# A graph network on one core: 16-bit register tables in rows of their own, and a last layer that opens with three chunks

## The chip, the cores and the metric

The kernel runs on one core of a Trainium2 chip. The metric is device time in microseconds (us): 929.83 us is the median of 3 runs (929.37 to 930.28).

## What is computed

3125 nodes with 256 features, 50000 edges sorted by destination. Cut to what matters:

```
deg  = count of edges into a node + 1;  dinv = deg ** -0.5
conv(h, W, b) = agg(dinv[src]*dinv[dst] * (h @ W)[src] over edges into dst) + dinv**2 * (h @ W) + b
y  = conv(relu(conv(relu(conv(x, W1, b1)), W2, b2)), W3, b3)
x1 = layernorm(x + y)
hn = x1 @ W_neigh;  sparse = hn where it is among the 32 largest of its row, else 0
x2 = x1 @ W_self + sum(sparse[src] over edges into dst) / max(number of edges, 1)
out = layernorm(x1 + x2)
```

## The kernel before

**First stage: the adjacency matrix.** The sum over edges is made a matrix product with a dense matrix of edge counts, `AT` (fp16, in SBUF, 25 source tiles of 125 nodes by 3160 destinations). It is counted by 548 steps. A step takes 128 edges of one window of 20 destinations: a one-hot of the source's place in its tile (`lohot`, line 742 on VectorE for even steps, line 520 on GpSimd for odd ones) and a one-hot of source tile and destination (`keyhot`, line 744 on VectorE) are multiplied on TensorE (line 1053) and add into the PSUM bank of the window. Both one-hots live in rings of `RING` = 8, so step s is built once step s - 8 has been multiplied (`s_cnt`). ScalarE copies each pair of finished windows to `AT` (line 583) and zeroes the banks again (line 588), which frees them (`s_free`).

Three engines need numbers that are only known at run time, and load them from SBUF into their registers, at most `LOADS` = 32 values in one instruction (TENSOR_LOAD):

- TensorE, line 1045: the bank of each step, `bank_at`, int32, in a tile of its own. 17 loads of 32 and one of 4. It stands in TensorE's queue ahead of the step's matmul.
- SyncE, line 385: for each 4 steps (`GATE`) the count of freed windows that they need, `gate_at`, 16-bit unsigned, from byte 0 of row 0 of the tile `DG`. 4 loads of 32 and one of 10. SyncE waits for that count and then raises `s_go` (line 390), on which TensorE waits.
- ScalarE, line 578: for each pair of windows the count of steps that ends it, `ends_at`, 16-bit unsigned, 552 bytes behind the begin of `DG`. Loads of 32, 32 and 15.

In the compiled program `DG` begins at byte 216640 of its partition and `bank_at` at byte 223648, both multiples of 16; 552 is not one.

**Layers.** The 25 tiles are worked in `NC` = 7 chunks: chunk 0 has tiles 1 to 4, chunk 1 has tile 0, and each later one has 4 tiles. `chunks` writes out steps 0, 1 and 2 and loops over the rest, two a turn, with k = 3 and 4. Layers 1 and 2 are two of the convolutions. In layer 3, `aggregate` gives the third, VectorE normalises to x1 (`normalise`: evacuate at line 916, statistics at 923 and 928, then line 910 with GpSimd's `rstd`), TensorE transposes x1 (`transpose_x1`, line 1187) and multiplies it with the two weights (`self_and_neighbour`, line 1199), and VectorE finds the 32 largest (lines 981 and 987). GpSimd makes the low part of the sparse rows (line 556, `s_pl`). `tile_work` spreads transposes and products of the chunk before over the source groups q of `aggregate`, from q = `at` on.

**Layer 4** is the last aggregation, with `agg_group` (line 1087) and eight more matmuls a chunk with `minus16` that take the self-loop out again (line 1110). Source group 6 is the last chunk's tiles, whose top-32 is still being made when the layer begins. So chunks 0 and 1 first take groups 0 to 5 (with `tile_work` of layer 3's last chunk in between, at q = 1, 2 and 3 of chunk 0), then group 6, for which `aggregate` waits for `s_ph` and `s_pl`. Chunks 2 to 6 follow, two tiles at a time, over all groups. A chunk k has banks 2 * ((21 + k) % 2) and the next: chunk 0 banks 2 and 3, chunk 1 bank 0, chunk 2 banks 2 and 3 again, chunk 3 banks 0 and 1. Each waits by `s_aev` until VectorE has evacuated what was there. `s_used` counts finished groups. SyncE stores each normalised pair and then loads the residual rows (`base`) of the chunk after next into the same ring slots (`load_ring`, line 431).

Of the kernel before, what the change touches and what calls it, by code (L numbers as in the profile page):

```python
# [25 lines left out]
I32 = mybir.dt.int32  # L26
# [6 lines left out]
D = 256  # L33
# [51 lines left out]
    return range(max(0, p * PS - NW + 1) // 128, min(GK - 1, ((p + 1) * PS - 1) // 128) + 1)  # L85


def chunk(i):

    if isinstance(i, int) and i < 2:  # L90
        return (1, CT) if i == 0 else (0, 1)
    return CT * i - (CT - 1), CT
# [9 lines left out]
def pairs(nt):  # L102

    return [(j, min(j + 2, nt)) for j in range(0, nt, 2)]


def pairs_before(i):

    if isinstance(i, int) and i < 2:
        return 2 * i  # L110
    return 2 * i - 1
# [5 lines left out]
def gnn(nc, x, src, dst, w1, b1, w2, b2, w3, b3, wself, wneigh, out):  # L117
    def sb(name, shape, dt):
        return nc.alloc_sbuf_tensor(name, shape, dt).ap()
# [14 lines left out]
    S = SX[:, 0:XS0].bitcast(F32)  # L134
    X = SX[:, XS0:XS0 + NT * 2 * D]
    Xf = SX[:, XS0:].bitcast(F32).rearrange("p (t d) -> p t d", d=D)
    W = sb("W", [128, HB, 2 * D], F32)
    W3 = sb("W3", [128, HB, D], F32)
    W1p = sb("W1p", [128, HB, 2, D], F16)
# [10 lines left out]
    deg, dinv, sdeg, rdeg, rneigh = (tabs[0:TR, i, :] for i in range(5))  # L150
    rdeg1 = tabs[0:TR, 6, :]
    mhalf = tabs[0:TR, 5, :]
    bank_at = sb("bank_at", [1, NS], I32)
    lohot = sb("lohot", [128, RING, 128], F16)
    stats = sb("stats", [128, CT, 6], F32)
    mv = sb("mv", [128, CT, 2], F32)
# [25 lines left out]
    o += 4 * NS  # L182
    assert o <= XS0, o
    NGATE = NS // GATE
    gate_at = DG[0:1, 0:NGATE].bitcast(U16)[:, 0:NGATE]
    ends_at = DG[0:1, NGATE:NGATE + NW // 2].bitcast(U16)[:, 0:NW // 2]


    o = 0
# [158 lines left out]
    with nc.Block() as block:  # L348
# [329 lines left out]
        def _(dve):  # L678
# [221 lines left out]
            def normalise(i, k, before, bank, scale, ready, apart=False):  # L900


                t0, nt = chunk(i)
                base = done[0]

                def finish(h, a, b):
                    dve.wait_ge(s_rs, before + h + 1)
                    dve.wait_ge(s_mv, before + h + 1)
                    for j in range(a, b):
                        dve.tensor_scalar(ring_tile(k, j), ring_tile(k, j), mv[0:TR, j, 0:1], rstd[0:TR, j:j + 1],  # L910
                                          ALU.subtract, ALU.mult).then_inc(s_ln, 1)

                for h, (a, b) in enumerate(pairs(nt)):
                    ready(h)
                    for j in range(a, b):
                        last = dve.scalar_tensor_tensor(ring_tile(k, j),  # L916
                                                        P[0:TR, bank + j // 2, (j % 2) * D:(j % 2 + 1) * D],
                                                        scale[:, bass.ds(t0 + j, 1)], ring_tile(k, j),
                                                        ALU.mult, ALU.add)
                    last.then_inc(s_aev, 1)  # L920
                    dve.wait_ge(s_aev, before + h + 1)
                    for j in range(a, b):
                        last = dve.bn_stats(stats[0:TR, j, :], ring_tile(k, j))
                    last.then_inc(s_v, 1)
                    dve.wait_ge(s_v, base + before + h + 1)
                    dve.nop(nofuse=True)
                    for j in range(a, b):
                        last = dve.bn_aggr(mv[0:TR, j, :], stats[0:TR, j, :])  # L928
                    last.then_inc(s_mv, 1)
                    if apart:  # L930
                        finish(h, a, b)
                if not apart:
                    for h, (a, b) in enumerate(pairs(nt)):
                        finish(h, a, b)
# [61 lines left out]
            def layer4(i, k):  # L996
                def ready(h):

                    if k < 2:
                        dve.wait_ge(s_used, 3 * NC * NC + 2 * NC - 1 + k)  # L1000
                    else:
                        dve.wait_ge(s_used, 3 * NC * NC + 2 * NC * (i - 1) + NC * (h + 1))

                dve.wait_ge(s_xr[k % 2], len(ROWS) * (16 * (4 - k % 2) + 8 * (i + 2 - k % 2)))
                normalise(i, k, PAIRS + pairs_before(i), 2 * ((3 * NC + k) % 2), rneigh, ready, k >= 2)

            chunks(dve, layer4)

# [1 line left out]
        def _(pe):  # L1010
# [53 lines left out]
                    last.then_inc(s_dcol, 1)  # L1064
            pe.wait_ge(s_loops, 1)

            def agg_group(k, l, t0, tiles, tile, n, first, final):

                nt = tiles[1]
                for u in range(n):  # L1070
                    t = tile + u
                    if l < 2:
                        rhs = AT[0:TR, bass.ds(t * AC + t0 * TR, nt * TR)]
                        for h in range(2):
                            for a in range(2):
                                lhs = X[0:TR, bass.ds(t * 2 * D + a * D + h * 128, 128)]
                                last = pe.matmul(P[:, 2 * (k % 2) + h, 0:nt * TR], lhs, rhs,  # L1077
                                                 start=first and u == 0 and a == 0,
                                                 stop=final and u == n - 1 and a == 1)
                    else:  # L1080
                        for j in range(*tiles):
                            lhs = AT[0:TR, bass.ds(t * AC + (t0 + j) * TR, TR)]
                            for a in range(2):
                                rhs = X[0:TR, bass.ds(t * 2 * D + a * D, D)]


                                last = pe.matmul(P[0:TR, 2 * (k % 2) + j // 2, (j % 2) * D:(j % 2 + 1) * D],  # L1087
                                                 lhs, rhs, start=first and u == 0 and a == 0 and j % 2 == 0,
                                                 stop=final and u == n - 1 and a == 1
                                                 and (j % 2 == 1 or j == nt - 1))  # L1090
                return last

            def aggregate(i, k, l, between, groups=range(NC), tiles=None):

                t0, nt = chunk(i)
                tiles = tiles or (0, nt)
                kk = NC * l + k
                for q in groups:
                    if k == 0 and l == 0:
                        pe.wait_ge(s_x1, 4 * q + 1)  # L1100
                    elif k == 0 and q == NC - 1:
                        pe.wait_ge(s_ph, NT * l)
                        pe.wait_ge(s_pl, NT * l)
                    elif k == 0:
                        pe.wait_ge(s_re[q], PER * l)
                    if l == 3 and q == NC - 1:

                        for j in range(*tiles):
                            for a in range(2):
                                pe.matmul(P[0:TR, 2 * (kk % 2) + j // 2, (j % 2) * D:(j % 2 + 1) * D],  # L1110
                                          minus16[0:TR, :], X[0:TR, bass.ds((t0 + j) * 2 * D + a * D, D)],
                                          start=False, stop=False)
                    last = agg_group(kk, l, t0, tiles, 0 if q == 0 else 4 * q - 3, 1 if q == 0 else CT,
                                     q == 0, q == NC - 1)
                    last.then_inc(s_used, 1)
                    between(q)
# [87 lines left out]
            def tile_work(i, k, q, at=2):  # L1204

                nt = chunk(i)[1]
                if q == at:
                    for j in range(min(nt, 2)):
                        transpose_x1(i, k, j)
                if q == at + 1:  # L1210
                    for j in range(min(nt, 2)):
                        self_and_neighbour(i, k, j)
                    for j in range(2, nt):
                        transpose_x1(i, k, j)
                if q == at + 2:
                    for j in range(2, nt):
                        self_and_neighbour(i, k, j)
# [16 lines left out]
            def layer4(i, k):  # L1234
                if k == 0:

                    pe.wait_ge(s_aev, pairs_before(NC - 1))
                    aggregate(0, 0, 3, lambda q: tile_work(NC - 1, 4, q, 1), range(NC - 1))
                    pe.wait_ge(s_aev, PAIRS)
                    aggregate(1, 1, 3, lambda q: None, range(NC - 1))  # L1240
                    aggregate(0, 0, 3, lambda q: None, [NC - 1])
                    aggregate(1, 1, 3, lambda q: None, [NC - 1])
                elif k > 1:

                    for h, tiles in enumerate(pairs(CT)):
                        pe.wait_ge(s_aev, PAIRS + (h + 1 if k == 2 else pairs_before(i - 1)))
                        aggregate(i, k, 3, lambda q: None, tiles=tiles)

            chunks(pe, lambda i, k: layer12(i, k, 0))
# [23 lines left out]
```

## Time and profile before

| what | value |
|---|---|
| median of 3 runs | 929.83 us |
| the profiled execution: device time | 929.7 us |
| its span in the trace | 927.9 us |
| TensorE busy | 819.3 us (88%) |
| TensorE weight loads busy | 542.0 us (58%) |
| VectorE busy | 487.2 us (53%) |
| GpSimd busy | 275.5 us (30%) |
| ScalarE busy | 216.0 us (23%) |

The span is what the trace covers; the device time of the same execution is 1.8 us longer. Times in rows are from the span's start. Instructions of a sequencer, such as a register load, are not counted as busy; they appear with a q behind the engine's name (SPq, ACTq, PEldq).

### The profile page before, as it was taken

How to read it: one execution, taken by the hardware profiler on the slowest of the kernel's cores; microseconds unless marked ns; L12 is line 12 of the kernel's file. 1: busy time of each engine (PE TensorE's matmuls, PEld its weight loads, DVE VectorE, ACT ScalarE, POOL GpSimd, SP SyncE). 2: the span in 40 equal slices, each digit the busy share in tenths (PEclk: the TensorE clock that was granted, in tenths of full speed). 3: DMA queues.
4: the chain of work that ended last, by engine and by line, in shares of the span. 5: the costliest groups of instructions: out<-in, count | busy, mean ns of one | idle time of the engine just before them, and what ended most of it. 6: DMA issues, size and time to landing. Idle time of an engine off the chain costs nothing.

```text
span 927.9 us, 16212 instructions
## 1 busy us (share of the span) xinstructions
PE 819.3 (88%) x5180; PEld 542.0 (58%) x5180; DVE 487.2 (53%) x1650; ACT 216.0 (23%) x315; POOL 275.5 (30%) x377
## 2 busy tenths in 40 slices
PE   3577777657669999999999999999999998999997
PEld 1222222222225654555565555798899987999996
DVE  7699999879774222212221122236778666622222
ACT  0025567789781010111000000001111111000000
POOL 2599999879750000000000000021321121110000
PEclk9989888889679999999999999999999999999999
DMA  7100000000000100014010002311222143131110
GB/s 181 26 1 1 1 1 1 10 1 6 4 26 1 28 1 23 22 50 111 1 28 1 23 23 72 89 28 45 63 65 57 36 110 101 41 83 50 51 45 22
DMA packets 38034, 35.49 MB, mean 38 GB/s; under 512 B 3856, under 2 KB 37900, under 8 KB 37975
## 3 DMA queue, kind: packets, MB, share of 16 engines
q1 hardware_dynamic: 37615, 34.25, 14.1%
q10 hardware_dynamic: 360, 0.47, 0.4%
q8 instruction: 35, 0.57, 0.3%
q14 instruction: 24, 0.20, 0.1%
HBM read 19.77 MB, written 14.46 MB: 37 GB/s over the span
## 4 chain that ended last, share of the span: by engine, by line
PE 61%; DVE 18%; ACT 10%; issue 5%; SPq 2%; ACTq 2%; POOL 1%; DVEq 1%; DMA 0%; POOLq 0%
PE P L1077 29%; PE P L1087 21%; DVE SX L744 9%; ACT AT L583 4%; ACT P L588 4%; PE P L1149 4%; DVE lohot L742 3%; PE P L1053 3%; PE P L1199 2%; PE P L1132 2%; SPq L385 1%; DVE SX L987 1%; DVE B L981 1%; ACTq L578 1%; POOL SX L556 1%
## 5 line engine op out<-in xcount | busy, mean ns | idle before, releaser
L1087 PE MATMUL P<-SX,AT 125*125 125x256 f16 x2500 | 280.3, 274 | 0.0
L1087 PEld LDWEIGHTS P<-SX,AT 125*125 (+1 forms) x2500 | 275.7, 137 | 1.5 <-DVE SX L916 0.2
L1077 PE MATMUL P<-AT,SX 125*128 (+2 forms) x1400 | 272.4, 354 | 0.0
L1053 PE MATMUL P<-SX,lohot 128*128 128x500 f16 x548 | 168.4, 438 | 71.6 <-DVE SX L744 41.1
L520 POOL TENSOR_SCALAR lohot<-SX 128x125 f16<-128x125 f16 x274 | 211.6, 788 | 45.9 <-PE P L1053 33.4
L1077 PEld LDWEIGHTS P<-AT,SX 125*128 125x128 f16 x1400 | 128.4, 98 | 136.9 <-issue 3.2
L744 DVE TENSOR_SCALAR SX<-SX 128x500 f16<-128x500 f16 x548 | 184.6, 377 | 0.0
L1053 PEld LDWEIGHTS P<-SX,lohot 128*128 128x128 f16 x548 | 59.6, 109 | 180.1 <-issue 158.5
L540 POOL TENSOR_TENSOR SX<-SX,B 125x1024 f32<-125x1024 f32 (+1 forms) x7 | 14.8, 2117 | 354.5 <-DMA SX<-in_x 354.5
L583 ACT ACTIVATE AT<-P 128x1000 f16<-128x1000 f32 x79 | 78.2, 994 | 90.1 <-PE P L1053 90.0
L848 DVE SCALAR_TENSOR_TENSOR SX<-P,tabs,SX 125x256 f16<-125x256 f32 (+1 forms) x50 | 20.9, 478 | 129.4 <-ACT SX L620 129.4
L742 DVE TENSOR_SCALAR lohot<-SX 128x125 f16<-128x125 f16 x274 | 74.3, 271 | 23.9 <-PE P L1053 21.7
L588 ACT ACTIVATE P<-zero 128x1000 f32<-128x1000 f32 x75 | 75.5, 1007 | 7.2 <-ACT AT L583 0.4
L620 ACT ACTIVATE SX<-P,tabs 125x256 f16<-125x256 f32 (+1 forms) x50 | 19.8, 474 | 242.2 <-PE P L1149 242.2
L916 DVE SCALAR_TENSOR_TENSOR SX<-P,tabs,SX 125x256 f32<-125x256 f32 x50 | 21.9, 476 | 84.6 <-PE P L1087 79.8
L858 DVE TENSOR_SCALAR SX<-P 128x1000 f16<-128x1000 f32 (+1 forms) x14 | 15.2, 1089 | 68.8 <-PE P L1077 42.1
L556 POOL TENSOR_TENSOR SX<-SX 125x256 f16<-125x256 f32 x25 | 16.2, 669 | 113.4 <-ACT SX L661 113.4
L532 POOL TENSOR_SCALAR rstd<-mv 125x2 f32<-125x2 f32 (+1 forms) x26 | 5.8, 221 | 126.1 <-DVE mv L928 126.1
L981 DVE MAX8 B<-SX 125x8 f32<-125x256 f32 x100 | 37.5, 415 | 9.7 <-ACT SX L646 9.3
L987 DVE MATCH_REPLACE8 SX<-B,SX 125x256 f32<-125x256 f32 x100 | 40.2, 410 | 0.2 <-issue 0.2
L1199 PE MATMUL P<-W,DG 128*125 128x512 f16 x150 | 34.6, 379 | 1.0 <-DVE DG L957 1.0
L867 DVE TENSOR_TENSOR SX<-P,SX 128x1000 f16<-128x1000 f32 (+1 forms) x7 | 7.6, 1087 | 51.2 <-ACT SX L611 51.2
(117 smaller groups left out, 390.2 us busy)
## 6 DMA issues: line engine op xcount, KB each, us to landing
SX<-xparts SPq DMA_DIRECT2D x15, 448.0 KB
SX<-in_x SPq DMA_DIRECT2D x12, 448.0 KB
xparts<-SX SPq DMA_DIRECT2D x10, 448.0 KB
base<-SX SPq DMA_DIRECT2D x25, 112.0 KB
SX<-base SPq DMA_DIRECT2D x6, 448.0 KB
out<-SX SPq DMA_DIRECT2D x12, 224.0 KB
xparts<-SX SPq DMA_DIRECT2D x23, 112.0 KB
SX<-xparts SPq DMA_DIRECT2D x15, 52.0 KB
```

Of the source, the lines that this page charges most:

```text
L520: pool.tensor_scalar(lohot[:, s % RING, 0:TR], iota_lo[:, 0:TR], steptab[:, 1, s:s + 1], None, ALU.is_equal).then_inc(s_plo, 1)
L583: act.activation(ATt[:, :, 2 * WIN * j:2 * WIN * (j + 1)].rearrange("p t (b c) -> p b t c", b=2), P[:, b:b + 2, 0:KEYS].rearrange("p b (t ...
L588: act.activation(P[:, b:b + 2, 0:KEYS], zero32[:, :].unsqueeze(2).broadcast_to([128, 2, KEYS]), ACT.Copy).then_inc(s_free, 2)
L742: dve.tensor_scalar(lohot[:, s % RING, 0:TR], iota_lo[:, 0:TR], steptab[:, 1, s:s + 1], None, ALU.is_equal)
L744: dve.tensor_scalar(keyhot[:, s % RING, :], iota_key, steptab[:, 0, s:s + 1], None, ALU.is_equal).then_inc(s_hots, 1)
L981: dve.max(top8[0:TR, v, r, :], row).then_inc(s_topk, 1)
L987: dve.match_replace(neigh_left[v], top8[0:TR, v, r, :], row, GONE).then_inc(s_topk, 1)
L1053: pe.matmul(Pf[:, bass.ds(bank[s % LOADS], KEYS)], lohot[:, s % RING, :], keyhot[:, s % RING, :], start=False, stop=True, skip_group_check ...
L1077: last = pe.matmul(P[:, 2 * (k % 2) + h, 0:nt * TR], lhs, rhs, start=first and u == 0 and a == 0, stop=final and u == n - 1 and a == 1)
L1087: last = pe.matmul(P[0:TR, 2 * (k % 2) + j // 2, (j % 2) * D:(j % 2 + 1) * D], lhs, rhs, start=first and u == 0 and a == 0 and j % 2 == 0, ...
L1149: last = pe.matmul(P[0:TR, 6 + j // 2, (j % 2) * D:(j % 2 + 1) * D], hT[:, a, kt, j * TR:(j + 1) * TR], w, start=kt == 0 and (a, b) == PRO ...
L1199: last = pe.matmul(P[0:TR, 6 + slot2(k, j), :], x1T[:, slot2(k, j), a, h, :], W4p[h][b], start=h == 0 and (a, b) == PRODUCTS[0], stop=h == ...
```

## The change

The three tables move to a new tile `rows`, all unsigned 16-bit, each beginning at a multiple of 8 values, which is 16 bytes. `bank_at` goes from int32 to 16-bit. In layer 4 chunk 2 joins chunks 0 and 1: its groups 0 to 5 come ahead of the wait for the last chunk's rows, its group 6 behind those of chunks 0 and 1. For that it has banks 4 and 5. The last chunk's `tile_work` begins at q = 2 in place of 1. Chunk 3 waits, as it did, until chunks 0 and 1 are evacuated.

```diff
+def rows16(n):
+    return -(-n // 8) * 8
...
+    rows = sb("rows", [1, rows16(NS) + rows16(NS // GATE) + rows16(NW // 2)], U16)
...
-    bank_at = sb("bank_at", [1, NS], I32)
...
-    gate_at = DG[0:1, 0:NGATE].bitcast(U16)[:, 0:NGATE]
-    ends_at = DG[0:1, NGATE:NGATE + NW // 2].bitcast(U16)[:, 0:NW // 2]
+    bank_at = rows[:, 0:NS]
+    gate_at = rows[:, rows16(NS):rows16(NS) + NGATE]
+    ends_at = rows[:, rows16(NS) + rows16(NGATE):rows16(NS) + rows16(NGATE) + NW // 2]
...
-                    if k < 2:
-                        dve.wait_ge(s_used, 3 * NC * NC + 2 * NC - 1 + k)
+                    if k < 3:
+                        dve.wait_ge(s_used, 3 * NC * NC + 4 * (NC - 1) + 1 + k + h * (k == 2))
...
-                normalise(i, k, PAIRS + pairs_before(i), 2 * ((3 * NC + k) % 2), rneigh, ready, k >= 2)
+                normalise(i, k, PAIRS + pairs_before(i), 4 if k == 2 else 2 * ((3 * NC + k) % 2), rneigh, ready, k >= 2)
...
+            def bank_of(k, l):
+                return 4 if l == 3 and k == 3 * NC + 2 else 2 * (k % 2)
...
-                    aggregate(0, 0, 3, lambda q: tile_work(NC - 1, 4, q, 1), range(NC - 1))
+                    aggregate(0, 0, 3, lambda q: tile_work(NC - 1, 4, q, 2), range(NC - 1))
                     pe.wait_ge(s_aev, PAIRS)
                     aggregate(1, 1, 3, lambda q: None, range(NC - 1))
+                    for tiles in pairs(CT):
+                        aggregate(2, 2, 3, lambda q: None, range(NC - 1), tiles)
                     aggregate(0, 0, 3, lambda q: None, [NC - 1])
                     aggregate(1, 1, 3, lambda q: None, [NC - 1])
-                elif k > 1:
-
-                    for h, tiles in enumerate(pairs(CT)):
-                        pe.wait_ge(s_aev, PAIRS + (h + 1 if k == 2 else pairs_before(i - 1)))
+                    for tiles in pairs(CT):
+                        aggregate(2, 2, 3, lambda q: None, [NC - 1], tiles)
+                elif k > 2:
+
+                    for tiles in pairs(CT):
+                        pe.wait_ge(s_aev, PAIRS + pairs_before(i - 1))
                         aggregate(i, k, 3, lambda q: None, tiles=tiles)
```

`agg_group` and `aggregate` take their bank from `bank_of`.

## Rows read from the trace of the kernel before

**Rows 1.** Windows: stretch, its length, busy us of each engine, clock, DMA, GB/s
```profile
60.00:140.00 80.00, 60.57 (x198) 20.98 (x197) 78.42 (x298) 43.21 (x44) 76.87 (x100) 0.88 0.00 1
...
190.00:265.00 75.00, 52.23 (x171) 18.55 (x172) 61.89 (x234) 64.28 (x67) 60.08 (x78) 0.82 0.02 3
...
300.00:600.00 300.00, 300.00 (x1713) 163.77 (x1711) 65.68 (x130) 23.52 (x52) 0.00 (x0) 1.00 0.14 36
```
**Rows 2.** Register loads by source line: count, ns min/median/max, first and last start
```profile
L385 SPq TENSOR_LOAD <-DG x5: 2055/6454/6651, 24.4 to 245.7; - x5
...
L578 ACTq TENSOR_LOAD <-DG x3: 3356/6686/6881, 24.4 to 236.1; - x3
...
L1045 PEldq TENSOR_LOAD <-bank_at x18: 333/2130/2324, 24.5 to 262.4; - x18
```
**Rows 3.** Chain that ended last, the loads on it: start, us, what
```profile
24.41 6.65 SPq L385
...
159.54 5.70 ACTq L578
...
186.75 6.45 SPq L385
```
**Rows 4.** Timeline of PE, step groups of 32: start, us, count, idle before
```profile
31.25 5.87 PE L1053 MATMUL P<-SX,lohot 128*128 128x500 f16 x19 [6.44 <-SPq L390]
...
42.10 0.38 PE L1053 MATMUL P<-SX,lohot 128*128 128x500 f16 x1 [0.33 <-DVE SX L744]
44.52 6.34 PE L1053 MATMUL P<-SX,lohot 128*128 128x500 f16 x21 [2.04 <-DVE SX L744]
...
57.37 6.31 PE L1053 MATMUL P<-SX,lohot 128*128 128x500 f16 x21 [2.06 <-DVE SX L744]
63.90 1.31 PE L1053 MATMUL P<-SX,lohot 128*128 128x500 f16 x4 [0.22 <-DVE SX L744]
65.47 1.31 PE L1053 MATMUL P<-SX,lohot 128*128 128x500 f16 x4 [0.26 <-DVE SX L744]
...
193.38 7.56 PE L1053 MATMUL P<-SX,lohot 128*128 128x500 f16 x23 [5.52 <-SPq L390]
...
204.32 0.38 PE L1053 MATMUL P<-SX,lohot 128*128 128x500 f16 x1 [0.33 <-DVE SX L744]
...
263.79 1.03 PE L1053 MATMUL P<-SX,lohot 128*128 128x500 f16 x4 [0.99 <-SPq L390]
```
**Rows 5.** Timeline of ACT, the last four pairs of windows
```profile
263.56 3.67 ACT L583 ACTIVATE AT<-P 128x1000 f16<-128x1000 f32 x4
```
**Rows 6.** Timeline of PE, from layer 3's last chunk to layer 4's chunk 3
```profile
774.07 0.76 PE L1187 MATMUL P<-ident,SX 125*128 125x125 f32 x4 [3.38 <-DVE SX L910]
...
788.93 11.74 PE L1087 MATMUL P<-SX,AT 125*125 125x256 f16 x106
801.65 1.06 PE L1110 MATMUL P<-SX,minus 125*125 125x256 f16 x8 [0.98 <-POOL SX L556]
...
828.26 11.08 PE L1087 MATMUL P<-SX,AT 125*125 125x256 f16 x100
839.18 0.60 PE L1110 MATMUL P<-SX,minus 125*125 x4
```
**Rows 7.** Windows, columns as in rows 1, the stretch behind the 3.38 us wait
```profile
775.00:780.00 5.00, 5.00 (x32) 4.97 (x31) 1.34 (x4) 0.25 (x1) 0.00 (x0) 0.66 0.36 102
```
**Rows 8.** Chain that ended last: the group of matmuls behind the transposes
```profile
774.83 5.16 PE P L1087 x32
```
**Rows 9.** Timeline of DVE, the first evacuations of layer 4
```profile
806.32 0.88 DVE L916 SCALAR_TENSOR_TENSOR SX<-P,tabs,SX 125x256 f32<-125x256 f32 x2 [6.50 <-PE P L1087]
...
812.12 0.48 DVE L916 SCALAR_TENSOR_TENSOR SX<-P,tabs,SX 125x256 f32<-125x256 f32 x1
...
819.49 0.88 DVE L916 SCALAR_TENSOR_TENSOR SX<-P,tabs,SX 125x256 f32<-125x256 f32 x2 [4.64 <-DMA SX<-base]
...
822.72 0.74 DVE L910 TENSOR_SCALAR SX<-SX,mv,rstd 125x256 f32<-125x256 f32 x2 [1.22 <-POOL rstd L534]
```

More of the change, by code:

```diff
@@ L1065, in _ @@
             pe.wait_ge(s_loops, 1)
+            def bank_of(k, l):
+                return 4 if l == 3 and k == 3 * NC + 2 else 2 * (k % 2)
             def agg_group(k, l, t0, tiles, tile, n, first, final):
                 nt = tiles[1]
+                bank = bank_of(k, l)
                 for u in range(n):
@@ L1084, in agg_group @@
                                 rhs = X[0:TR, bass.ds(t * 2 * D + a * D, D)]
-                                last = pe.matmul(P[0:TR, 2 * (k % 2) + j // 2, (j % 2) * D:(j % 2 + 1) * D],
+                                last = pe.matmul(P[0:TR, bank + j // 2, (j % 2) * D:(j % 2 + 1) * D],
                                                  lhs, rhs, start=first and u == 0 and a == 0 and j % 2 == 0,
@@ L1109, in aggregate @@
                             for a in range(2):
-                                pe.matmul(P[0:TR, 2 * (kk % 2) + j // 2, (j % 2) * D:(j % 2 + 1) * D],
+                                pe.matmul(P[0:TR, bank_of(kk, l) + j // 2, (j % 2) * D:(j % 2 + 1) * D],
                                           minus16[0:TR, :], X[0:TR, bass.ds((t0 + j) * 2 * D + a * D, D)],
```

## The prediction

> **What bounds the kernel now.** I read the busy time by stretch first, then the register loads line by line, then the timeline of TensorE around each of them, and last the opening of layer 4. Three regimes show [rows 1]. From 300 us on TensorE is simply full: only work or gaps taken from it count there. Between 60 and 140 us VectorE is busy 78.4 of 80 us and GpSimd 76.9, TensorE 60.6: the one-hots bound the steps. Between 190 and 265 us ScalarE is the fullest (64.3 of 75 us), and VectorE follows with 61.9.
>
> Between the steps stand the register loads [rows 2]. TensorE's take 2.13 us for 32 values and 0.333 us for 4, so (2130 - 333) / 28 = 64 ns a register, and nearly nothing besides. SyncE's take 6.45 us for 32 and 2.06 us for 10: 200 ns a register. ScalarE's take 6.69 us for 32 and 3.36 us for 15: 196 ns. On the chain that ended last stand none of TensorE's but two of SyncE's (6.65 us ahead of the first step, 6.45 us at 186.75) and one of ScalarE's with 5.70 us [rows 3]. TensorE's cost little because the rings cover them: four steps take 1.57 us (63.90 to 65.47), 0.394 each, so 32 take 12.6 us, and a whole group with its load takes 57.37 - 44.52 = 12.85 us [rows 4]. During a gap of 2 us VectorE and GpSimd build up to 8 steps ahead, 8 x 0.394 = 3.1 us of cover.
>
> **The tables.** What sets 64 against 200 ns? The change turns `bank_at` from int32 into 16-bit, so this decides everything. Two things differ between the fast loads and the slow ones: the type and the engine. Alignment does not: the gate values already lie on multiples of 16 bytes (byte 0 of `DG`, then every 64 bytes) and take 200 ns; the ends values lie 8 bytes off and take 196 ns. Two different engines agree within 2% on 16-bit values. So I take the type as the cause, which makes the new TensorE load SyncE's 6.45 us for 32 and 0.056 + 4 x 0.2 = 0.86 us for 4. The bounds: no lower than 1.07 us (16 bytes now cost 2.13 / 8 = 0.27 us, and 64 bytes are four such pieces), no higher than ScalarE's 6.69 us. I take 6.45, the row with the same type, alignment and count. The load still sits in TensorE's queue ahead of 32 matmuls, and VectorE, GpSimd and ScalarE all wait for those.
>
> The trace has groups that began with a full ring after an idle of over 5 us: from first start to the last step's start they take 42.10 - 31.25 = 10.85 us and 204.32 - 193.38 = 10.94 us [rows 4]; I take 10.9. From that start to the next group's first it is 44.52 - 42.10 = 2.42 us, the load's 2.13 and 0.29 around it. With 6.45 it is 6.74 us, more than the 3.1 us of cover, so each group starts with a full ring: a group takes 10.9 + 6.74 = 17.64 us in place of 12.85.
> - The first load still lies beside SyncE's first (6.65 us), so step 0 stays at 31.25.
> - The last four steps start at 31.25 + 17 x 10.9 + 16 x 6.74 + 0.86 + 0.29 = 325.5 us, before at 263.79 [rows 4]: 61.7 us later.
> - ScalarE stops being a bound: 33 pairs of its instructions in 190 to 265 us go with 171 steps [rows 1], 6.2 pairs a group at 64.28 / 33 = 1.95 us is 12.1, under 17.64. So its last four evacuations no longer queue. Before, they end at 267.2 [rows 5], 3.4 us behind the last four steps' start; after it is 1.03 for the steps and 1.1 for one evacuation (3.67 / 4 = 0.92 and the time to start). Stage: 61.7 - 1.3 = **+60.4 us**.
> - SyncE's second exposed load (6.45 us for step 384) now coincides with TensorE's own for step 384 and costs nothing beyond it. ScalarE's load of 5.70 us hides as well; its alignment may give it 6.45 for 6.69, worth 0.2 at most.
> - Bounds of this term: if a group behind the gap took only what VectorE needs, 24 x 0.394 + 0.4 = 9.9 us, it is 17 less, +43. With 6.69 us a load it is 16 x 0.24 more, +64.
>
> The Trainium skill (Runtime: NRT & Kernel Launch, section on instruction fetch mechanics) puts a bulk register load at about 200 ns a register. The 16-bit rows here agree with it (200 and 196), the int32 row does not (64). By that rule the count of registers alone sets the load, the type nothing, and this edit would be worth nothing: 924.5 in all, the time of the first rival below, in whose chance it lies.
>
> **The opening of layer 4.** TensorE does the same matmuls in another order. Before, it idles from 770.69 on 3.38 us for VectorE's normalised rows ahead of the transposes at 774.07, and 0.98 us at 801.65 for GpSimd's low part [rows 6]. Behind the first wait the granted clock is 0.66 of full for 5 us [rows 7], and 32 matmuls take 5.16 us where 32 take 3.49 at full clock (100 take 839.18 - 828.26 = 10.92, 0.109 each) [rows 6, 8].
> - `tile_work` at q = 2: 32 more matmuls, 3.5 us, stand ahead of the transposes and fill 3.38 us. The transposes stay at about 774.2; the top-32 behind them starts no later.
> - Chunk 2's groups 0 to 5: 21 source tiles x 4 x 2 = 168 matmuls, 18.3 us, ahead of the second wait. TensorE comes to it at 813.8: transposes at 774.2, from them to the end of the tile work 788.93 - 774.07 - 1.67 = 13.2 us, then 74 + 168 matmuls, 26.4. The rows are ready before 801.65. Gone.
> - Sum: 3.38 + 0.98 + 1.67 of slow clock + 0.2 for eight matmuls that took 1.06 in place of 0.87 behind the second wait = -6.2 us.
> - What is late next: chunk 3 needs chunks 0 and 1 evacuated. VectorE needs 812.60 - 806.32 = 6.3 us from the start of chunk 0's evacuation to the end of chunk 1's [rows 9], plus 0.15 to start. Before, chunk 2 waited only for chunk 0's banks pair by pair and had them. TensorE now has behind chunk 0's group 6 only 10 + 40 matmuls, 5.45 us. New wait: 6.45 - 5.45 = 1.0 us, behind it up to 0.2 of slower clock. Net **-5.2 us**; bounds -6.2 (no wait) and -3 (GpSimd's `rstd` or the semaphores make it 3 us).
> - Chunk 2's own evacuation waits for its residual rows, which come 819.49 - 812.12 = 7.4 us behind the end of chunk 0's last line 910, at which chunk 1's evacuation starts [rows 9]: chunk 0 ends on TensorE at 818.2, its line 910 ends at 818.4 + 5.8 = 824.2, the rows land at 831.6, and two pairs at 823.46 - 819.49 = 4.0 us are out at 839.6. Chunk 4 wants that at 847. Covered by 7 us; without it VectorE's lateness would go to TensorE one for one.
>
> **Sum.** 60.4 - 5.2 = +55.2 us on the profiled execution's own 929.7 us (span 927.9 and 1.8 around it) gives 984.9. The median of the runs is 929.83, 0.13 above, so 985.
>
> **The rivals.**
> - **Engine, not type (faster).** TensorE's sequencer reads a value in 64 ns whatever its size, and SyncE and ScalarE need 200. Place: line 1045. Then loads stay at 2.13 us or fall to 1.07, hidden by the 3.1 us of cover either way, since a group is 12.85 against 12.6. It decides as long as the new load stays under about 2.8 us. Stage 0 to -0.5, total 929.8 - 5.2 = 924.5. For it: nothing in the trace separates type from engine. Against: two other engines agree.
> - **Rows fetched 16 bytes at a time for all (much faster).** If the new tile makes every 16-bit load as cheap as 64 ns a register, the first step comes 4.5 us sooner, SyncE's load at 186.75 gives 4.3, ScalarE's 4.2, less about 1 where VectorE takes over: -12. Total 912. Against: SyncE's values have that alignment now. The Trainium skill (SBUF — State Buffer, the note on cachelines) says that accesses to the same 16-byte line run at full rate and that twice as many 16-bit values fit one; no row here shows it for register loads.
> - **The tables do nothing and the opening loses.** The wait for chunk 1's evacuation would have to be over 6 us, against 1.0 worked out: 931.
>
> **How the numbers follow.** A change is told from none above 0.2%, 1.9 us. Type as the cause: 0.58, 985, its own range 969 to 994. Engine: 0.25, 921 to 928. All loads fast: 0.14, 908 to 916. The opening loses: 0.03. To leave out no more than 2 in 10 the range must reach the fast cases: 909 to 994. Faster 0.37, same 0.03, slower 0.60.
>
> **What would show it.** Line 1045's median: 6.4 us (mine), 2.1 or less (rivals). Step groups 17.6 us apart, ScalarE mostly waiting. Line 385 still 6.45. In layer 4 no wait of 3.38 us, no clock of 0.66 behind it, line 1110's first wait gone, and a wait of about 1 us on VectorE ahead of chunk 3. I am wrong if line 1045 stays under 3 us; then only the 5 us remain.

## The result: 8.3% slower, outside the range

The changed kernel takes 1007.72 us (median of 4 runs, 1005.91 to 1009.01) against 930.06 us before (4 runs, 929.37 to 932.08). The ratio is 1.083, 95% interval 1.0805 to 1.0854. The direction was the forecast one. The size was +77.7 us where +55.2 was forecast, and the range ended at 994.

The profiled execution took 1008.29 us with a span of 1006.5, 78.6 us more than before. The register loads of the changed kernel, line 392 on SyncE, 585 on ScalarE, 1052 on TensorE (columns as in rows 2):

```profile
L392 SPq TENSOR_LOAD <-rows x5: 2054/6457/6652, 24.4 to 325.6; - x5
...
L585 ACTq TENSOR_LOAD <-rows x3: 3336/6707/6940, 24.4 to 316.0; - x3
...
L1052 PEldq TENSOR_LOAD <-rows x18: 984/7522/8944, 24.4 to 345.0; - x18
```

SyncE and ScalarE stand where they stood [rows 2]. TensorE's median went from 2.13 to 7.52 us: (7522 - 984) / 28 = 233 ns a register. One of its loads took 8.94 us, the maximum of the row. The timeline of TensorE shows what that does to the step groups of 32 (start, us, count, idle before):

```profile
32.42 7.50 PE L1060 MATMUL P<-SX,lohot 128*128 128x500 f16 x23 [7.65 <-SPq L397]
...
51.19 5.82 PE L1060 MATMUL P<-SX,lohot 128*128 128x500 f16 x19 [7.43 <-issue]
...
62.05 0.38 PE L1060 MATMUL P<-SX,lohot 128*128 128x500 f16 x1 [0.34 <-DVE SX L751]
69.85 7.55 PE L1060 MATMUL P<-SX,lohot 128*128 128x500 f16 x23 [7.43 <-issue]
...
314.26 6.38 PE L1060 MATMUL P<-SX,lohot 128*128 128x500 f16 x20 [7.42 <-issue]
...
334.06 7.41 PE L1060 MATMUL P<-SX,lohot 128*128 128x500 f16 x23 [6.52 <-SPq L397]
...
346.22 1.03 PE L1060 MATMUL P<-SX,lohot 128*128 128x500 f16 x4 [0.88 <-DVE SX L751]
```

A group with its load takes 69.85 - 51.19 = 18.66 us, against 12.85 before [rows 4]. From its first start to its last it is 62.05 - 51.19 = 10.86 us, the 10.9 of the prediction; the rest is the load and 0.28 around it. The one-hots no longer bound: in the windows, VectorE and GpSimd are busy 55 of 80 us where they were busy 78 and 77 [rows 1] (columns as in rows 1):

```profile
60.00:140.00 80.00, 42.31 (x134) 15.07 (x133) 55.10 (x210) 24.05 (x24) 54.63 (x71) 0.76 0.00 1
```

Layer 4 opens as forecast. TensorE's timeline:

```profile
857.81 0.76 PE L1199 MATMUL P<-ident,SX 125*128 125x125 f32 x4
...
871.00 26.58 PE L1099 MATMUL P<-SX,AT 125*125 125x256 f16 x242
897.42 1.04 PE L1122 MATMUL P<-SX,minus 125*125 125x256 f16 x8
...
908.53 9.38 PE L1099 MATMUL P<-SX,AT 125*125 125x256 f16 x84 [1.12 <-DVE SX L923]
```

The transposes wait for nothing where they waited 3.38 us [rows 6], the 242 matmuls run through to the minus matmuls with no gap, and ahead of chunk 3 stands a new wait of 1.12 us on line 923, VectorE's evacuation.

### The profile page after: what moved, and what is told of

Same layout as the page of the kernel before. It is cut to its first block, busy times and chain, and to the rows that moved or that the text cites. A ratio compares the mean times of both kernels' runs of the same rounds, so it can differ in the third digit from the quotient of the medians.

```text
span 1006.5 us, 16212 instructions
## 1 busy us (share of the span) xinstructions
PE 824.4 (82%) x5180; PEld 543.4 (54%) x5180; DVE 486.6 (48%) x1650; ACT 216.7 (22%) x315; POOL 277.3 (28%) x377
## 4 chain that ended last, share of the span: by engine, by line
PE 62%; DVE 16%; issue 11%; ACT 6%; SPq 2%; POOL 1%; ACTq 0%; DVEq 0%; DMA 0%; POOLq 0%
PE P L1089 26%; PE P L1099 21%; DVE SX L751 8%; PE P L1060 6%; PE P L1161 3%; ACT P L595 3%; ACT AT L590 3%; DVE lohot L749 3%; PE P L1211 2%; SPq L392 2%; PE P L1144 2%; DVE SX L994 1%; DVE B L988 1%; DVE SX L923 1%; POOL tabs L532 1%
## 5 line engine op out<-in xcount | busy, mean ns | idle before, releaser
L1060 PE MATMUL P<-SX,lohot 128*128 128x500 f16 x548 | 175.0, 459 | 147.4 <-issue 112.9
L1060 PEld LDWEIGHTS P<-SX,lohot 128*128 128x128 f16 x548 | 62.4, 114 | 259.8 <-issue 236.4
L627 ACT ACTIVATE SX<-P,tabs 125x256 f16<-125x256 f32 (+1 forms) x50 | 19.8, 475 | 242.1 <-PE P L1161 242.1
```

What stands on the lines that cost most here:

```text
L1060: pe.matmul(Pf[:, bass.ds(bank[s % LOADS], KEYS)], lohot[:, s % RING, :], keyhot[:, s % RING, :], start=False, stop=True, skip_group_check ...
```

## The experiments

**One part alone.** `e1_tables_only` has the three tables as in the change and layer 4 as before; `e2_opening_only` the reverse.

```diff
 # e1_tables_only, against the kernel before
-    bank_at = sb("bank_at", [1, NS], I32)
-    gate_at = DG[0:1, 0:NGATE].bitcast(U16)[:, 0:NGATE]
...
+    bank_at = rows[:, 0:NS]
+    gate_at = rows[:, rows16(NS):rows16(NS) + NGATE]
...
 # e2_opening_only, against the changed kernel: the same lines the other way
```

> The three tables as in the change, layer 4 as before. Theory (the type of the values sets the price of a register load, and TensorE's loads of 7.5 us are the whole loss): line 1052's counterpart 7.52 us, step groups 18.65 us apart, last four steps about 82 us later than before, 1012 us in all. Rival (part of the loss comes from the new opening of layer 4): under 1005 us.

> Three chunks open layer 4, the tables as before. Theory: the waits of 3.38 and 0.98 us and the slow clock behind the first go, a wait of 1.1 us on VectorE comes: 5.2 us less, 924.7 us. Rival (the matmuls are conserved and the waits come back elsewhere): 929 to 931 us.

e1: 1013.52 us, ratio 1.0873 (1.0838 to 1.0908). e2: 925.12 us, ratio 0.9935 (0.9912 to 0.9958). So the tables cost about 83 us and the opening gives 5.2 (4 to 8 by its interval), and the two add up to the whole (1013.5 - 5.2 = 1008.3 for 1007.7). In e1 the waits of 3.38 and 0.98 us ahead of layer 4's transposes and minus matmuls stand as they did before; in e2's timeline both are gone and one of 1.13 us has come, as in the changed kernel:

```profile
776.38 0.76 PE L1198 MATMUL P<-ident,SX 125*128 125x125 f32 x4
...
827.10 9.38 PE L1098 MATMUL P<-SX,AT 125*125 125x256 f16 x84 [1.13 <-DVE SX L922]
```

**Type or engine?** `e3_int32_rows` is the changed kernel with int32 tables. The values that SyncE and ScalarE wait against go through a maximum with 1.

```diff
-    rows = sb("rows", [1, ...], U16)
+    rows = sb("rows", [1, ...], I32)
...
-                    sp.wait_ge(s_free, free[j])
+                    sp.wait_ge(s_free, smax(free[j], 1))
...
-                act.wait_ge(s_cnt, ends[j % LOADS])
+                act.wait_ge(s_cnt, smax(ends[j % LOADS], 1))
```

> The changed kernel with all three tables in int32, on the same rows at multiples of 16 bytes (the two that are waited against go through a maximum with 1). Type theory: SyncE's load of 32 falls from 6.46 to 2.1 us, ScalarE's from 6.7 to 2.1 to 2.5, TensorE's from 7.52 to 2.13; first step at 26.9 us in place of 31.25 to 32.4; 912 us in all. Engine theory (SyncE and ScalarE need 200 ns a register whatever the type): their loads stay at 6.46 and 6.7 us, 924.7 us in all.

912.96 us, ratio 0.9809 (0.9783 to 0.9836): 912 was expected of the type, 924.7 of the engine. The loads fell on all three engines:

```profile
L393 SPq TENSOR_LOAD <-rows x5: 959/1866/2062, 24.6 to 234.6; - x5
...
L586 ACTq TENSOR_LOAD <-rows x3: 1635/1973/2171, 24.6 to 226.7; - x3
...
L1053 PEldq TENSOR_LOAD <-rows x18: 335/2130/2318, 24.7 to 251.4; - x18
```

**Does the start count?** `e4_int32_shifted` is e3 with the tables 4, 8 and 12 bytes behind a multiple of 16.

```diff
-    bank_at = rows[:, 0:NS]
-    gate_at = rows[:, rows16(NS):rows16(NS) + NGATE]
+    bank_at = rows[:, 1:1 + NS]
+    gate_at = rows[:, rows16(NS) + 2:rows16(NS) + 2 + NGATE]
...
```

> As e3_int32_rows, with the tables beginning 4, 8 and 12 bytes behind a multiple of 16. If the type alone sets the price: TensorE 2.13, SyncE 1.87, ScalarE 1.97 us for 32 values, 913 us in all. If 4-byte values need the start at a multiple of 16 bytes to be fetched four at a time: about 6.4 to 7.5 us each, the time of the changed kernel, 1005 to 1010 us.

1009.45 us, ratio 1.0841 (1.0815 to 1.0868), the time of the changed kernel. A shift of 4 to 12 bytes costs 96 us against e3:

```profile
L393 SPq TENSOR_LOAD <-rows x5: 2067/6478/6672, 24.6 to 325.5; - x5
...
L586 ACTq TENSOR_LOAD <-rows x3: 3402/6853/7018, 24.6 to 315.8; - x3
...
L1053 PEldq TENSOR_LOAD <-rows x18: 1000/7537/8805, 24.6 to 345.1; - x18
```

So for 32 values the type is one part of the condition, and the start is another. That a 16-bit table is slow from an aligned start (line 392) did not show that the start never counts.

**The prices one by one.** `e5_probe` adds 14 loads of a small table behind each engine's last work.

> The changed kernel, and behind each engine's last work 14 register loads whose values nobody uses: 32 values as int32, uint32, int16, uint16, uint16 from byte 8 and byte 2, uint8, int32 from byte 4 and byte 8, int32 with a stride of 8 bytes, then 8 and 1 values as int32 and uint16. Type theory (4-byte values are fetched 16 bytes at a time, 0.27 us each, smaller ones singly): on all five engines about 2.1 us for int32 and uint32 from a multiple of 16 bytes, 6.4 to 7.5 us for the 2-byte and 1-byte types at every start, about 6.4 for the stride. If int32's price also hangs on the start, the loads from byte 4 and 8 take over 3 us. Engine theory: 2.1 us on TensorE alone.

Its trace holds none of them, and e6, which differs in using the values, has all 14 on each engine: here the loads whose values nobody uses did not get to the chip. So e5 says nothing on the question, and at 1007.67 us is one more run of the changed kernel. `e6_probe_used` uses the first and last value of each load:

```diff
+        def load(ap):
+            _, got = nc.values_load_multi_w_load_instructions(ap, engines=[engine], ...)
+            for v in (got[0], got[-1]):
+                nc.engines[engine].wait_ge(s_dc, smax(v, 1))
+                nc.engines[engine].sem_inc(s_probe[engine], 1)
```

> The changed kernel, and behind each engine's last work 14 register loads whose first and last values are each waited against once, through a maximum with 1. Type theory (4-byte values are fetched 16 bytes at a time, 0.25 us each, smaller ones singly): on all five engines about 1.9 to 2.2 us for 32 values as int32 and uint32 from a multiple of 16 bytes; 6.4 to 7.5 us as int16, uint16 and uint8 at every start; 8 values 0.6 us as int32 and 1.7 as uint16. If the start counts for int32, the loads from byte 4 and byte 8 take over 3 us; the stride of 8 bytes about 6.4 us. Rival (the start alone counts, and 16-bit values from byte 8 are the slow ones): uint16 from byte 0 under 2.2 us.

Line 365 of its trace, on TensorE, in order: int32 from byte 0, uint16 from byte 0, uint16 from byte 2, int32 from byte 4, all of 32 values; then 8 values as int32 and as uint16:

```profile
L365 PEldq TENSOR_LOAD <-probe x1: 2157/2157/2157, 995.5 to 995.5; - x1
...
L365 PEldq TENSOR_LOAD <-probe x1: 7522/7522/7522, 1009.5 to 1009.5; - x1
...
L365 PEldq TENSOR_LOAD <-probe x1: 7517/7517/7517, 1025.7 to 1025.7; - x1
...
L365 PEldq TENSOR_LOAD <-probe x1: 7565/7565/7565, 1041.8 to 1041.8; - x1
...
L365 PEldq TENSOR_LOAD <-probe x1: 598/598/598, 1066.3 to 1066.3; - x1
...
L365 PEldq TENSOR_LOAD <-probe x1: 1925/1925/1925, 1067.5 to 1067.5; - x1
```

All engines, from the same trace, in ns (one load each, so single values can be disturbed by what the engine did besides):

```
                        TensorE  VectorE  GpSimd  ScalarE  SyncE
32 x int32,  byte 0        2157     3003    2253     2184   2072
32 x uint32, byte 0        2165     2117    2214     1994   1882
32 x int16,  byte 0        8062     7134    7114     6693   6462
32 x uint16, byte 0        7522     7117    7112     6682   6457
32 x uint16, byte 8        7527     7120    7101     7177   6462
32 x uint16, byte 2        7517     7104    7098     7542   6459
32 x uint8,  byte 0        7546     7135    7132     7404   6480
32 x int32,  byte 4        7565     7147    7141     7441   6496
32 x int32,  byte 8        7552     7130    7128     7377   6481
32 x int32,  every second  7548     7134    7117     6700   6472
 8 x int32,  byte 0         598      608     577      557    530
 8 x uint16, byte 0        1925     1832    1816     2307   1658
 1 x int32 / uint16     314/295  325/297 310/283  294/274 287/264
```

Three conditions together give the low price: a 4-byte type, neighbouring values, and an aligned start. If one fails, each register is paid singly, and then the engine counts: about 200 ns on SyncE, 222 on VectorE and GpSimd, 209 to 236 on ScalarE, 235 on TensorE (7522 / 32). One value costs about the same in either type (314 and 295), and four cost hardly more than one as aligned int32 (333, rows 2's minimum): it looks like one fetch of 16 bytes for four registers. The runs do not show the fetches themselves.

How coarse the alignment must be is only half shown. Starts 4, 8 and 12 bytes off are slow (e4, e6), but all fast loads here begin at multiples of 32 bytes within their tile, so a start at an odd multiple of 16 was not tried. That 16 is enough is inferred from the price, which goes up by four registers at a time (4 values 333 ns, 8 values 598).

A fourth condition shows in the last, shorter loads of int32 tables. ScalarE's 15 values took 1635 ns in e3, and in e8 too, where its loads of 16 took 1022 to 1224; in e9 its last load, of 7 values, took 1167 ns where 8 took about 550:

```profile
L586 ACTq TENSOR_LOAD <-rows x10: 547/556/1167, 24.2 to 238.1; - x10
```

So what is left over after the last whole group of four seems to be paid singly. SyncE's rows say the same (10 values 959 ns and 16 values 971 in e8, 2 values 478 and 8 values about 524 in e9).

**Does the cover count?** `e7_pe_loads_of_16` is the changed kernel with 16 values in each of TensorE's loads.

```diff
-                if s % LOADS == 0:
-                    n = min(LOADS, NSTEP - s)
+                if s % 16 == 0:
+                    n = min(16, NSTEP - s)
```

> The changed kernel with 16 values in place of 32 in each of TensorE's loads. Theory (the rings cover 3.1 us of each load, and the rest is lost): a load takes 3.8 us, a group of 16 steps 4.7 + 4.07 = 8.8 us, so 32 steps take 17.5 in place of 18.66: about 990 us. Rival (nothing is covered once TensorE is behind; the price goes by registers): 18.7 us for 32 steps, 1007 us.

971.02 us, ratio 1.043 (1.0406 to 1.0453): 36.7 us better than the changed kernel, twice what I expected. As many registers are loaded and at the same price, so the sum of the loads alone does not set the loss; how much of each the rings cover counts. The load took 3.79 us as expected, but the groups are shorter. From the timeline, the second of the 35 groups and the last but one, 32 groups apart:

```profile
40.05 6.45 PE L1060 MATMUL P<-SX,lohot 128*128 128x500 f16 x16 [3.00 <-issue]
...
306.76 3.13 PE L1060 MATMUL P<-SX,lohot 128*128 128x500 f16 x13 [3.23 <-issue]
```

(306.76 - 40.05) / 32 = 8.33 us a group of 16, 16.7 for 32 steps, where I had put 17.5. From a group's first start to its last step's start it is 8.33 - 3.79 - 0.28 = 4.3 us, where I had 4.7, from a group of 32 less 16 steps' worth of one-hots. Over 34 groups that is most of the 19 us between 990 and 971; why a short group takes less than that was not tried.

**Smaller loads where they are cheap.** `e8_int32_loads_of_16` and `e9_int32_loads_of_8` are e3 with `LOADS` at 16 and at 8; `e10_int32_loads_of_16_again` is e8 again, beside e9 on one chip.

```diff
-LOADS = 32
+LOADS = 16
```

> As e3_int32_rows, with 16 values in each load of all three engines. Theory: the first load of TensorE takes 1.2 us in place of 2.3 and step 0 starts 1.1 us sooner; the later loads stay hidden under the rings: 911.9 us. Rival (the 0.3 us around each load adds up, 17 more of them): 914 us or more.

> As e8_int32_loads_of_16, with 8 values in each load. Theory (TensorE's own time now bounds): 32 steps take 32 x 0.30 + 4 x (0.60 + 0.29) = 13.2 us on TensorE against 12.6 on VectorE and GpSimd, so step groups of 32 take 13.2 in place of 12.6 us, 10 us more over the stage, 918 us. Rival (loads of 0.60 us stay hidden, and step 0 starts 0.5 us sooner): 907.8 us.

> The same kernel as e8_int32_loads_of_16 on another chip or at another time, to stand beside e9 on one chip: 908.3 us.

e8: 908.28 us, ratio 0.9756 (0.9737 to 0.9775). e9: 906.02 us, 0.9738 (0.9717 to 0.9758). e10: 908.50 us, 0.977 (0.9745 to 0.9794), so on one chip loads of 8 are 2.5 us better than loads of 16. The first step starts earlier, as expected (25.79 us in e8, 27.28 in e3). The rest of e8's gain was not: I had taken the loads of e3 as fully covered. Timelines of e3, of e8 and of e9:

```profile
53.96 6.62 PE L1061 MATMUL P<-SX,lohot 128*128 128x500 f16 x21 [2.03 <-DVE SX L752]
...
67.05 5.87 PE L1061 MATMUL P<-SX,lohot 128*128 128x500 f16 x19 [2.03 <-DVE SX L752]
```

```profile
44.32 2.43 PE L1061 MATMUL P<-SX,lohot 128*128 128x500 f16 x9 [1.00 <-DVE SX L752]
...
56.94 2.40 PE L1061 MATMUL P<-SX,lohot 128*128 128x500 f16 x9 [1.03 <-DVE SX L752]
```

```profile
40.16 1.95 PE L1061 MATMUL P<-SX,lohot 128*128 128x500 f16 x7 [0.48 <-DVE SX L752]
...
52.78 1.91 PE L1061 MATMUL P<-SX,lohot 128*128 128x500 f16 x7 [0.52 <-SPq L398]
```

32 steps take 13.09 us in e3 and 12.62 in e8 and e9, which is the one-hots' own 32 x 0.394. With gaps of 2.0 us in TensorE's work the granted clock was 0.89 in the stretch from 80 to 120 us, with gaps of 1.0 us it was 1.00 (windows of e3, then of e8: stretch, length, TensorE busy, clock, DMA, GB/s):

```profile
80.00:120.00 40.00, 30.25 (x100) 0.89 0.00 1
```

```profile
80.00:120.00 40.00, 28.82 (x102) 1.00 0.01 1
```

The traces place the half microsecond at the rings. Between 60 and 180 us, some nine groups, VectorE waits 6 times (1.6 us in all) and GpSimd 9 times (3.5 us) for TensorE to release a slot in e3, and neither waits once in e8. So in e3 the rings are already full at times, although the load and the 0.3 us around it stay under the 3.1 us of cover; that figure is an upper bound of what they hide. How much the lower clock adds to these waits is not separated. e9 refuted my expectation of 918 us: I had given TensorE 0.30 us a step, and at 12.62 us for 32 steps it was not the bound.

## Why the prediction was wrong

- **The sign and the main mechanism were right.** 16-bit values cost TensorE three and a half times as much, the load stands ahead of 32 matmuls, and it exceeds the ring's cover of about 3.1 us. That the type and not the engine separates 64 from 200 ns was argued from two engines and is shown by e3.
- **The step that failed is the size of the load**: "I take 6.45", with "no higher than ScalarE's 6.69 us". It measured 7.52. Type, alignment and count were matched with SyncE's row, the engine was not, and e6 shows that it matters (200 ns a register on SyncE, 235 on TensorE). The upper bound was no bound: it was the highest row of two other engines. With 7.52 in the same sum the total is 984.9 + 16 x 1.07 = 1002, beyond the range's 994 by this term alone.
- **What it cost.** TensorE begins the layers at 353.29 in place of 271.55 us, 81.7 later, where the prediction had 60.4. Of the 21.3 us between, 16 loads x 1.07 are 17.1. The first load, 7.71 us, now outlasts SyncE's 6.65, so step 0 starts at 32.42: 1.2. The load from 230.6 on took 8.94 us in place of 7.52: 1.4. The group from 314.26 took 19.8 us in place of 18.66, with ScalarE's load of 15 values on the chain: 1.1. ScalarE's last four evacuations still queue, which the prediction had gone: they end at 348.96, 2.7 us behind the last four steps' start, where it had 2.1: 0.6. Together that is 21.4. The load of 8.94 us runs beside ScalarE's issue of three transfers (line 601, 3.96 us from 232.00) and comes at the same step in e1 (8.95); its cause was not tried.

```profile
345.29 3.67 ACT L590 ACTIVATE AT<-P 128x1000 f16<-128x1000 f32 x4
...
353.29 1.83 PE L1089 MATMUL P<-AT,SX 125*128 125x500 f16 x4
356.34 3.93 PE L1089 MATMUL P<-AT,SX 125*128 125x500 f16 x9 [1.21 <-DVE SX L796]
```

- **The group's 10.9 us held** (10.86), so 18.66 = 10.86 + 7.52 + 0.28.
- **"Alignment does not"** was right of 16-bit values (e6: 7522, 7527, 7517 ns from bytes 0, 8 and 2) and so of this change, and wrong of int32 (e4). The rows of before could not show it: both 16-bit tables were slow, one with an aligned start and one without. The old `bank_at` was fast because it happened to meet the conditions.
- **The opening** was right: -5.2 us forecast, -5.2 measured (e2), with the new wait at 1.12 us for 1.0. In the changed kernel it shows from 353.29 to the end as 3.1 us less than from 271.55 before, since 2.1 us are lost at the start of layer 1: 68 matmuls and what waits in them take 19.2 us there, 17.1 before. A new wait of 1.2 us on VectorE is part of it, in e1 too (1.20 us); the rest goes with the granted clock, 0.58 over the first 10 us of the layer where it was 0.72. The prediction had no term for either, and why the wait came was not tried.
- **The rivals.** By e3, "engine, not type" is out. "Rows fetched 16 bytes at a time for all" had the right unit with the wrong types: e3 lands at 913.0 where 912 was worked out for all loads fast. The Trainium skill (Runtime: NRT & Kernel Launch, section on instruction fetch mechanics) has about 200 ns a register: e6 agrees roughly for loads of 32 values that miss a condition (202 on SyncE, 235 on TensorE), and 67 ns (2157 / 32) for aligned int32 goes against it, so for those the measurement decides. That page of the Trainium skill (its terms) describes register loads from HBM; these come from SBUF. The Trainium skill (SBUF — State Buffer, the note on cachelines) counts 4 fp32 or 8 bf16 values that can be reached at full rate on one 16-byte line; for register loads the rows show no such gain of 16-bit values.

## What to carry to other kernels

By these runs register tables belong in a 4-byte type, dense, on rows that begin at multiples of 32 bytes (16 may be enough), with loads of a multiple of four values. On TensorE a load's price is then 0.27 us for four registers; a table that misses one of the first three pays 0.20 to 0.24 us for each register, by engine. Where a load stands ahead of an engine's work, compare it with the depth of what runs ahead of that engine (8 steps of 0.394 us here): splitting it helped here even though the sum stayed (e7, -37 us). And a price carried from one engine to another needs a margin of its own; the highest row of other engines is no upper bound. The version that comes of it here, three chunks at the opening, int32 tables on aligned rows and loads of 8, runs 2.6% faster than the kernel before.

## What the hardware showed unexpectedly

- The price of one register at a time differs by engine: about 200 ns on SyncE, 222 on VectorE and GpSimd, 235 on TensorE (e6).
- Seven aligned int32 values took ScalarE longer than eight: 1167 ns and about 550 (e9).
- A shift of an int32 table by 4 bytes makes its load 3.5 times as long (2157 to 7565 ns, e6), with no change in what is loaded.
- TensorE's granted clock from 80 to 120 us was 0.89 with gaps of 2.0 us between groups and 1.00 with gaps of 1.0 us, at the same work (e3, e8).
